# A one-layer perceiver block: self-attention in two halves, a one-plane position look-up, and look-up results added in PSUM

**Trace summary.** The page is one execution under the profiler, slowest core; times in us unless marked ns, Lnnn a source line. Parts: engine busy times, 40 slices in busy tenths (PEclk is TensorE's granted clock), DMA queues, the critical chain, the costliest instruction groups (busy, mean ns, idle before and its releaser), DMA issues.

```text
span 138.6 us, 3087 instructions; the slowest of 8 cores (136.9 to 138.6 us)
## 1 busy us (share of the span) xinstructions
PE 112.9 (82%) x1257; PEld 69.9 (50%) x1257; DVE 79.2 (57%) x251; ACT 51.3 (37%) x148; POOL 25.1 (18%) x33
## 2 busy tenths in 40 slices
PE   6586899989979698896999990003999999999993
PEld 2165677658768364874553850001346343445582
DVE  0135478987579935498354129999941477222220
ACT  3006576493236654347520122066241013222330
POOL 6010724500017232370501005000000100000000
PEclk9975579999999999999999999655599999999999
DMA  3789999999999996100029999960000000000000
GB/s 72 175 219 233 286 319 286 336 303 275 316 326 325 319 311 264 51 0 0 5 59 311 276 313 302 296 267 0 0 5 0 0 0 0 5 0 0 0 5 19
DMA packets 8652, 21.74 MB, mean 157 GB/s; under 512 B 1853, under 2 KB 5695, under 8 KB 7231
## 3 DMA queue, kind: packets, MB, share of 16 engines
q1 hardware_dynamic: 8207, 20.89, 48.4%
q10 hardware_dynamic: 432, 0.66, 2.0%
HBM read 21.48 MB, written 0.07 MB: 156 GB/s over the span
## 4 chain that ended last, share of the span: by engine, by line
PE 40%; issue 20%; DVE 18%; ACT 9%; DMA 7%; POOL 3%; SPq 1%; POOLq 0%; DVEq 0%
PE bank L829 10%; PE bank L553 8%; DMA arena<-in_ctx_main 7%; PE bank L846 6%; ACT e L465 4%; PE bank L560 4%; DVE e L965 3%; ACT aqk L396 2%; PE bank L837 2%; DVE e L955 2%; PE bank L699 2%; DVE mx L960 2%; PE bank L616 2%; PE bank L779 1%; POOL arena L376 1%
## 5 line engine op out<-in xcount | busy, mean ns | idle before, releaser
L560 PE MATMUL bank<-idle 128*128 128x512 f16 x108 | 32.1, 433 | 13.9 <-DVE arena L1181 12.6
L560 PEld LDWEIGHTS bank<-idle 128*128 128x128 f16 x108 | 10.8, 110 | 26.7 <-issue 18.4
L699 PE MATMUL bank<-arena,e 128*64 128x129 f32 x156 | 10.6, 278 | 2.9 <-DVE e L986 2.2
L699 PEld LDWEIGHTS bank<-arena,e 128*64 128x64 f32 x156 | 8.4, 136 | 5.7 <-DVE e L986 5.7
L339 POOL TENSOR_TENSOR aqk<-aqk 128x1024 f16<-128x1024 f32 x4 | 9.0, 2254 | 11.3 <-ACT aqk L435 11.3
L1275 DVE SCALAR_TENSOR_TENSOR arena<-arena,bank 128x256 f32<-128x256 f32 x8 | 3.4, 419 | 10.7 <-ACT arena L537 10.7
L537 ACT ACTIVATE arena<-bank 128x256 f32<-128x256 f32 x8 | 3.1, 384 | 15.4 <-PE bank L829 15.4
L553 PE MATMUL bank<-q,arena 128*128 128x64 f16 x234 | 7.9, 193 | 0.7 <-ACT q L423 0.7
L553 PEld LDWEIGHTS bank<-q,arena 128*128 128x128 f16 x234 | 7.2, 98 | 1.3 <-ACT q L423 1.0
L332 POOL TENSOR_TENSOR ln_r<-ln_var,minus_half 128x1 f32<-128x1 f32 x3 | 1.7, 559 | 34.2 <-DVE ln_var L888 34.2
L509 ACT ACTIVATE arena<-arena 128x512 f32<-128x512 f32 x8 | 4.8, 628 | 7.6 <-DVE arena L1181 7.6
(11 more groups left out here) (187 smaller groups left out, 212.1 us busy)
## 6 DMA issues: line engine op xcount, KB each, us to landing
gu_early<-in_gu SPq DMA_DIRECT2D x4, 1024.0 KB, 11.2
aqk<-in_aqk SPq DMA_DIRECT2D x1, 2048.0 KB, 15.7
dn_early<-in_dn SPq DMA_DIRECT2D x4, 512.0 KB, 16.4
aqk<-in_gu SPq DMA_DIRECT2D x2, 1024.0 KB, 10.2
arena<-in_gu SPq DMA_DIRECT2D x2, 1024.0 KB, 12.5
arena<-in_ctx_main SPq DMA_DIRECT2D x3, 512.0 KB, 10.6
av<-in_av SPq DMA_DIRECT2D x1, 1024.0 KB, 17.6
wo<-in_wo SPq DMA_DIRECT2D x1, 1024.0 KB, 12.8
```

The source lines that it names most:

```text
L560: pe.matmul(bank[:, b, :], idle16[:, 0:P], idle16[:], start=True, stop=True)
L699: last = pe.matmul(U[c * N:(c + 1) * N], e32[:, t], X[:, t, c], start=(t == 0), stop=(t == MT - 1))
```

**Starting point.**

| what | value |
|---|---|
| time, median of 3 runs (range) | 141.47 us (140.26 to 142.33) |
| span of the profiled execution | 138.6 us |
| busy, TensorE / VectorE / ScalarE / GpSimd | 112.9 / 79.2 / 51.3 / 25.1 us |
| projections of the self-attention start | 76.25 us |
| 88.5 to 96 us: VectorE busy, granted TensorE clock | 7.29 of 7.50 us, 0.50 |
| 96 to 100 us: VectorE busy, granted TensorE clock | 3.97 of 4.00 us, 0.50 |
| 100 to 105.2 us: VectorE busy, granted TensorE clock | 2.46 of 5.20 us, 0.89 |
| second residual made | 107.27 us |

**Computes.**

```python
def cope(q, sim, pos_emb):
    G = sigmoid(sim)
    P = flip(cumsum(flip(G, -1), -1), -1)
    P = minimum(P, 63)
    E = einsum('bnc,ct->bnt', q, pos_emb)
    E_ceil, E_floor = take_along_axis(E, ceil(P)), take_along_axis(E, floor(P))
    w = P - floor(P)
    return w * E_ceil + (1.0 - w) * E_floor
sim = einsum('bid,bjd->bij', q, k) * 64 ** -0.5
sim = sim + cope(q, sim, pos_emb)
out = einsum('bij,bjd->bid', softmax(sim), v)
x = x + out @ Wout + b_out
```

**Patch.** The self-attention is cut into two halves of eight heads (four column groups), each with its own PSUM banks. TensorE projects queries and keys of the first half, then queries of the second, makes the first half's scores and table, and then does the rest. The table is one plane of 65 columns (the last is zero) in two buffers; the first move is read from PSUM. Before the last move ScalarE copies the plane and the plane shifted by one column into two planes `ends`, and the last round picks into both. VectorE makes the difference of the two and its product with the fraction; TensorE adds the value and this product to the scores in PSUM by multiplying with the identity. The position is capped in its last column only. ScalarE makes the second half's gates whole. Transposes, head products and output product are done by halves. GpSimd makes no table of differences. In the diff, most removed lines are left out (they stand in the kernel above); the reads of the masks and picks take 65 columns instead of 64.

```diff
-        mask = over(len(BITS) * KN // 2, I16).rearrange("p (b t n) -> p b t n", b=len(BITS), t=KC)
-        tab = over(2 * 2 * KN).rearrange("p (a k t n) -> p a k t n", a=2, k=2, t=KC)
+        shift16 = over(KN1 // 2, I16).rearrange("p (t n) -> p t n", t=KC)
+        mask = over(len(BITS) * KN1 // 2, I16).rearrange("p (b t n) -> p b t n", b=len(BITS), t=KC)
+        tab = over(2 * KN1).rearrange("p (a t n) -> p a t n", a=2, t=KC)
+        ends = over(2 * KN).rearrange("p (k t n) -> p k t n", k=2, t=KC)
...
-        QP, KP, VP = bank[:, 0, :], bank[:, 1, :], bank[:, 2, :]
-        SE = bank[:, 3:5, :].rearrange("p b (t k n) -> p (b t) k n", k=2, n=N)
-        AT = [bank[:, 5 + g, 0:2 * P] for g in range(2)]
-        O = bank[:, 0:2, :]
-        Y = bank[:, 2, 0:P]
+        HT4 = KC // 2
+        HN = HT4 * N
+        hv = [slice(g * HT4, (g + 1) * HT4) for g in range(2)]
+        QP, KP = ([bank[:, 2 * w + g, 0:HN] for g in range(2)] for w in range(2))
+        SIM = [bank[:, 4 + g, 0:HN].rearrange("p (t n) -> p t n", n=N) for g in range(2)]
+        EP = [bank[:, 6 + g, 0:HN].rearrange("p (t n) -> p t n", n=N) for g in range(2)]
+        VP = bank[:, 0, :]
+        AT = [bank[:, 2 + g, 0:2 * P] for g in range(2)]
+        O = [[bank[:, b, 0:HN // 2] for b in pair] for pair in ((0, 1), (5, 6))]
+        Y = bank[:, 4, 0:P]
...
-            for g in range(2):
-                hs = slice(g * KC // 2, (g + 1) * KC // 2)
-                pool.wait_ge(tab0_made, g + 1)
-                pool.tensor_tensor(tab[:, 0, 1, hs, 0:N - 1], tab[:, 0, 0, hs, 1:N], tab[:, 0, 0, hs, 0:N - 1],
-                                   ALU.subtract).then_inc(tab1_made, 1)
...
+                act.wait_ge(q_proj, g + 1)
+                act.activation(qT[:, hv[g]], QP[g].rearrange("p (t n) -> p t n", n=N), ACT.Copy,
+                               scale=1.0 / WS).then_inc(q_taken, 1)
+            def half_gates(g):
+                act.wait_ge(sim_full, g + 1)
+                act.activation(gate[:, hv[g]], SIM[g], ACT.Tanh, scale=0.5).then_inc(gate_tanh, 1)
+            def both_tables(g):
+                act.activation(tab[:, 0, hv[g], 0:N], EP[g], ACT.Copy)
+                act.activation(tab[:, 1, hv[g], 0:N], EP[g], ACT.Copy).then_inc(tab_made, 1)
+            half_gates(0)
+            both_tables(0)
+            half_gates(1)
+            act.wait_ge(gate_tanh, 2)
+            act.activation(gate[:, hv[1]], gate[:, hv[1]], ACT.Copy, bias=0.5, scale=0.5).then_inc(gate_made, 1)
+            both_tables(1)
+            def move(g, i):
+                cur, first = i % 2, BITS[i]
+                act.wait_ge(picked, 2 * i + g + 1)
+                act.activation(tab[:, 1 - cur, hv[g], first:], tab[:, cur, hv[g], first:], ACT.Copy).then_inc(moved, 1)
             for g in range(2):
+                move(g, 0)
             act.wait_ge(v_proj, 1)
             act.activation(v32, VP, ACT.Copy).then_inc(v_taken, 1)
+            for i in range(1, len(BITS) - 2):
                 for g in range(2):
                     move(g, i)
+            for g in range(2):
+                act.wait_ge(picked, 2 * (len(BITS) - 2) + g + 1)
+                for k in range(2):
+                    ins = act.activation(ends[:, k, hv[g]], tab[:, 0, hv[g], k:k + N], ACT.Copy)
+                ins.then_inc(ends_made, 1)
             act.wait_ge(logit_done, 1)
             for t in range(HT4):
+                ins = act.activation(lg[:, t], SIM[0][:, t], ACT.Exp, bias=hmax[:, t:t + 1], accum_out=hsum[:, t:t + 1])
             ins.then_inc(p_exp, 1)
             act.wait_ge(logit_done, 2)
             act.activation(lg[:, HT4:], lg[:, HT4:], ACT.Exp).then_inc(p_exp, 1)
+            def take_turned(g):
                 act.wait_ge(aT_full, g + 1)
                 act.activation(aT[:, 2 * g:2 * g + 2], AT[g].rearrange("p (u n) -> p u n", u=2), ACT.Copy).then_inc(aT_done, 1)
+            def take_heads(g):
+                act.wait_ge(o_full, g + 1)
+                act.activation(oT[:, 0, 2 * g:2 * g + 2], O[g][0].rearrange("p (u n) -> p u n", n=N),
+                               ACT.Copy).then_inc(heads_done[g], 1)
+            take_turned(0)
+            take_turned(1)
+            take_heads(0)
+            take_heads(1)
...
+            def project(w, out, g, done):
+                for i, t in enumerate(range(g * HT4, (g + 1) * HT4)):
+                    last = split(out[g][:, i * N:(i + 1) * N], lambda a, c: aqk16[:, w, a, c, t * P:(t + 1) * P],
+                                 lambda b, c: xT16[:, b, c * N:(c + 1) * N], i == 0, i == HT4 - 1)
                 last.then_inc(done, 1)
+            def sims(g):
+                pe.wait_ge(q_taken, g + 1)
+                pe.wait_ge(k_taken, g + 1)
+                for r0 in range(2):
+                    for i in range(HT4):
+                        t = g * HT4 + i
+                        for out, r, mov in ((SIM[g], r0, kT[:, t]), (EP[g], 1 - r0, pos_tab[:])):
+                            rows = slice(r * DH, (r + 1) * DH)
+                            last = pe.matmul(out[rows, i], qT[rows, t], mov[rows], start=(i == 0), stop=(i == HT4 - 1))
+                last.then_inc(sim_full, 1)
+            project(0, QP, 0, q_proj)
+            project(1, KP, 0, k_proj)
+            project(0, QP, 1, q_proj)
+            pe.wait_ge(in_pos, 16)
+            sims(0)
+            project(1, KP, 1, k_proj)
             pe.wait_ge(xT32_done, 1)
             pe.wait_ge(in_av, 16)
...
+            sims(1)
             values(0)
             values(C - 1).then_inc(v_proj, 1)
+            pe.wait_ge(picked, 7)
+            idle(7, 8)
+            def add_value(g):
+                pe.wait_ge(picked, 2 * (len(BITS) - 1) + g + 1)
+                pe.matmul(SIM[g].rearrange("p t n -> p (t n)"), ident,
+                          ends[:, 0, hv[g]].rearrange("p t n -> p (t n)"), start=False, stop=False,
+                          skip_group_check=True)
+            def add_slope(g):
+                pe.wait_ge(slope_done, g + 1)
+                pe.matmul(SIM[g].rearrange("p t n -> p (t n)"), ident, fr[:, hv[g]].rearrange("p t n -> p (t n)"),
+                          start=False, stop=True, skip_group_check=True).then_inc(cope_added, 1)
+            add_value(0)
+            add_value(1)
+            add_slope(0)
+            add_slope(1)
+            idle(7, 3)
             pe.wait_ge(logit_done, 2)
+            idle(7, 2)
             pe.wait_ge(p_exp, 1)
+            idle(7, 2)
+            def turn_heads(g):
                 pe.wait_ge(p_done, g + 1)
                 for u in (2 * g, 2 * g + 1):
                     last = pe.transpose(AT[g][:, (u % 2) * P:(u % 2 + 1) * P],
                                         lg[:, 2 * u:2 * u + 2].rearrange("p t n -> p (t n)"), ident)
                 last.then_inc(aT_full, 1)
+            def attend_heads(g):
                 pe.wait_ge(aT_done, g + 1)
+                for u in range(2):
                     for h in range(2):
                         for r in range(2):
                             rows, out = slice(r * N, (r + 1) * N), slice(h * DH, (h + 1) * DH)
+                            first = ((2 * g + u) * 2 + h) * DH
+                            last = pe.matmul(O[g][r][out, u * N:(u + 1) * N], v32[rows, first:first + DH],
+                                             aT[rows, 2 * g + u, h * N:(h + 1) * N], start=True, stop=True)
+                last.then_inc(o_full, 1)
+            def merge_heads(g):
+                pe.wait_ge(heads_done[g], 2)
+                for t in range(g * HT4, (g + 1) * HT4):
+                    for c in range(C):
+                        last = pe.matmul(Y[c * N:(c + 1) * N], oT[:, t % 2, t // 2], wo[:, t, c], start=(t == 0),
+                                         stop=(t == KC - 1))
+                return last
+            pe.wait_ge(v_taken, 1)
+            turn_heads(0)
+            idle(7, 1)
+            turn_heads(1)
+            attend_heads(0)
+            attend_heads(1)
             pe.wait_ge(in_wo, 16)
+            merge_heads(0)
+            merge_heads(1).then_inc(y_full, 1)
...
+            for g in range(2):
+                dve.wait_ge(k_proj, g + 1)
+                dve.tensor_scalar(kT[:, hv[g]], KP[g].rearrange("p (t n) -> p t n", n=N), DH ** -0.5 / WS, None,
+                                  ALU.mult).then_inc(k_taken, 1)
+                if g == 0:
+                    dve.memset(fl[:, :, 0:1], MAGIC).then_inc(pads_made, 1)
+                    dve.memset(fl[:, :, N:N1], MAGIC + N).then_inc(pads_made, 1)
+                    dve.memset(tab[:, :, :, N:N1], 0.0).then_inc(pads_made, 1)
...
+            def set_mask(i):
+                for g in range(2):
+                    dve.wait_ge(half_step[g], half_steps[g])
+                dve.tensor_scalar(mask[:, i], shift16[:], BITS[i], None, ALU.bitwise_and).then_inc(mask_made, 1)
+            def running_gates(g):
```

(139 more changed lines are left out.)

78 lines of the change are left out of this document (7 added, 71 removed).

**Predicted.** VectorE was taken to set the pace from the first projection to the second residual. Terms 1.8 + 0.6 + 1.2 - 0.3 + 0.9 gave 4.2 us less, with 0.5 us kept back: 137.8 us, range 136.0 to 140.3.

**After the run.** New time over old: 0.9669, so faster.

The changed kernel takes 136.28 us (median of 4 runs, 136.04 to 137.02), against 141.06 us for the kernel before in the same comparison. The ratio is 0.9669, with a 95% interval of 0.9628 to 0.9710: 4.67 us less, the interval being 4.1 to 5.2 us. The profiled run has spans of 131.8 to 134.6 us on its cores, where before had 136.9 to 138.6 us.

A forecast was written before the change was run, and what follows sets the result against it.

The forecast's parts named there:

- 0.5 us in reserve: Whole stretch: 0.5 us of the summed gain kept back for waits in the shorter rounds of the look-up.
- Head start of 1.8 us: Projections to first gate work: half the scores come early, so VectorE's gates start at 80.8 instead of 82.61 us.
- 0.6 us from shorter steps before the look-up: Before the look-up: capping only the last column and moving a gate affine to ScalarE save some 0.6 us.
- Look-up, 1.2 us: Rounds of picks: one plane saves about 2.4 us, less one mask and a wait for ScalarE; 1.2 us gained.
- one mask more: Look-up: an additional mask set against the saving of about 2.4 us in the first five rounds; no size of its own.
- wait for ScalarE's end planes: Look-up: a new wait of 0.5 to 0.9 us for ScalarE's copies into the two end planes.
- strongest counter-case: Look-up and adding: ScalarE paces every round, fillers before the adding products run late at half clock; 141.8 us, no own chance.
- Logits, 0.3 us lost: Adding of scores: VectorE passes go, but the maximum waits for TensorE's float32 product and two hand-overs; 0.3 us lost.
- second half of the counter-case: Ahead of the logits: the eight fillers before the adding products run late at half clock; no separate size or chance.
- Output, 0.9 us: Head products to output product: in halves, the first half of the output product covers the second copy; 0.9 us gained.

**Why the prediction was right, and which of its steps did not hold.**

The kernel went from 141.06 to 136.28 us, a ratio of 0.9669. The main cause is the look-up in one plane instead of two, which gives VectorE, the engine that sets the pace of the self-attention, fewer elements to move. With the two-plane look-up put back, and the halves kept, the kernel took 138.68 us, 2.4 us more. In the trace that is 2.17 us: 1.68 us in the rounds, where the elements are, 0.39 us ahead of them and 0.10 us in the softmax. The second cause is the output in halves: undone, it cost 1.0 us. The rest, about 1.4 us of the trace, was won ahead of the look-up: 0.78 us because the scores no longer wait for the scaling of all keys, 0.48 us in VectorE's steps up to the first pick, and 0.18 us because the first half's scores come early.

The prediction was 137.8 us, from a sum of 4.2 us less 0.5 us in reserve; the stretches of the trace give 4.70 us, and the reserve was not needed. That the two sums lie so close is in part luck: what the prediction took as won ahead of the look-up was 0.57 us too much, and its terms for look-up, logits and output were together 1.02 us too small.

- **Head start of 1.8 us, and 0.6 us from shorter steps before the look-up.** The first gate step did come 1.80 us sooner, but the first pick only 1.83 us sooner instead of 2.4. This is the step that failed. It took the first half's start for the start of the whole: VectorE then waited 0.76 us for the second half's gates, since those scores waited for keys projected only after the first half's scores. With all scores released together the first pick came just 0.18 us later, and the time was the same, 136.31 us. With only the second half's keys projected ahead of the first scores that wait was gone and the first pick came 0.76 us sooner. Of the 1.83 us, 0.78 us came because the scores no longer wait for the scaling of all keys, 0.87 us because the steps of VectorE got shorter, and 0.18 us from the early scores.
- **What made the steps shorter.** The prediction named the cap of the last column only and a gate step moved to ScalarE. By the rows these gave together next to nothing. In the kernel before, a scan and a cap of VectorE that started beside GpSimd's subtractions took 1029 and 626 ns, their twins 684 and 279 ns: 0.69 us of the 0.87 us. Another 0.17 us came because the first pick now waits for one mask and not for two. No run undid the two alone. With the two-plane look-up put back, which brings back GpSimd's subtractions and the wait for two masks, the steps took 0.39 us more, 0.22 us of it in a cap beside GpSimd. The prediction had not counted GpSimd at all.
- **Look-up, 1.2 us.** Right in its mechanism, too small: 1.68 us. The picks of the first five rounds shrank as forecast, from 5.8 to 3.45 us (the sums of their rows). But the "one mask more" that was put against this does not exist, as both kernels make six masks. The wait for ScalarE's end planes was 0.52 us, where the sum had taken the upper end of 0.5 to 0.9 us. The rounds in between stayed VectorE's: ScalarE's moves, 0.70 us for two, fitted in, so the strongest counter-case (ScalarE paces every round) did not come.
- **Logits, 0.3 us lost.** Measured: nothing lost in the median, 4.71 against 4.72 us, but 4.69 to 5.01 us by core where before had 4.70 to 4.73 us. Whether it costs anything hangs on TensorE's clock. With all scores released together, the maximum waited 0.53 us for the adding products on a core where the clock was back at 2.4 GHz, and 1.68 us on one where it was still at 1.2 GHz. The second half of the counter-case, fillers and products at half clock, is thus real, on single cores. Adding on VectorE instead, with fillers that keep TensorE's clock up, takes 0.69 us more to the logits and 0.16 us more behind them. By the trace, moving the adding to TensorE was worth it; in the time the difference is 0.4 us, which the intervals do not separate.
- **Output, 0.9 us.** Right in size: 1.13 us in the trace, and putting the output back in series brought 1.10 us of it back there. The mechanism was named in part. That the output product covers the second copy is worth 0.72 us; another 0.36 us come from the second half's transposes, which no longer stand behind the first head products.

That the shorter stretch at the lower clock would itself explain the gain is ruled out for the output: with that stretch as short as in the changed kernel but the output in series, it took 6.70 us, against 6.73 us before. In these runs the clock cost time only where useful products fell into its lower level.

**What to carry to other kernels.**

Where a stage is cut in halves, the later half's inputs decide what the head start is worth: look for the wait ahead of the second half before the gain of the first is counted. On the engine that sets the pace count elements, not instructions, and count also which other engine works beside it on the same memory: here that was worth more than the two savings that had been planned. Work moved to TensorE behind a stretch in which it stood idle ran here at whatever clock that stretch had left (1.03 or 1.91 us for the same products), so its price must be taken at both levels.

**What the runs showed of the hardware.**

- A VectorE scan of 256 float32 that was under way when a GpSimd subtraction began took 684 ns; the next, started within the subtraction, took 1029 ns. A cap of 256 columns took 279 and 626 ns, one of 4 columns 0.17 and 0.39 us.
- A predicated copy of 252 float32 in four rows of 63 took 0.44 us and one of 504 in two planes 0.73 us: half the elements are not half the time.
- The same four records of adding products, 256 columns of float32, took 1.03 us at a clock of 1.00 and 1.91 us at 0.50.
- The time from the first filler to the return of the clock differed by core: on the two cores shown, fillers began at 88.57 and 89.71 us and the clock was back by 92 and only after 95.5 us.
- After a pause of 2.37 us TensorE kept 1.00 through the next fillers on one core and fell to 0.50 less than 2 us later, though it was at work again. All eight cores of that run had such a pause, of 2.37 to 3.19 us, and a fall to 0.50 near its end or behind it; the run with more fillers did not lose this time.
- ScalarE's exponential of 64 columns took 304 to 317 ns out of PSUM and 332 to 351 ns out of SBUF.
